# Softmax row sums of a decoder layer: one VectorE reduction in place of GpSimd's fold adds, in a newly planned order

## The edit

The four fold steps of GpSimd and their buffers are gone, and VectorE's sum reads all 64 exponentials of a head. Waits on semaphores that other waits already cover are dropped (two examples stand below), and a few waits that guard buffers are added. The lists of all engines and the PSUM banks come from a new plan; of the lists the cut shows the ends of TensorE's and VectorE's. The fillers are 278 instead of 150.

```diff
@@ GpSimd
-            def do_fold32_0(n):
-                pool.wait_ge(sems["expA0_done"], n + 1)
-                pool.tensor_tensor(fold32(n)[:, 0:8], exp_rows(n)[:, 0:8, 0:32], exp_rows(n)[:, 0:8, 32:64], ALU.add)\
-                    .then_inc(sems["fold32_0_done"], 1)
-            def do_fold16_0(n):
-                pool.wait_ge(sems["fold32_0_done"], n + 1)
-                pool.tensor_tensor(fold16(n)[:, 0:8], fold32(n)[:, 0:8, 0:16], fold32(n)[:, 0:8, 16:32], ALU.add)\
-                    .then_inc(sems["fold16_0_done"], 1)
...
@@ TensorE
             def do_pvA(n):
-                pe.wait_ge(sems["pT0_ready"], n + 1)
                 pe.wait_ge(sems["pT1_ready"], n + 1)
...
-            hold_clock(10, 4)
-            do_h_t(12); do_o_t_B(15); do_down(12); pe.wait_ge(sems["h1_done"], 14); do_yB(15)
-            hold_clock(46, 7)
-            do_xq_t(14); do_h_t(13); do_up1(14); do_up0(14); do_down(13); do_xq_t(15); do_up0(15)
-            pe.wait_ge(sems["fin_ready"], 14); do_up1(15); pe.wait_ge(sems["h1_done"], 16); do_h_t(14)
+            hold_clock(22, 3)
+            do_o_t_B(15); do_down(11); do_yB(15); do_xq_t(13); pe.wait_ge(sems["fin_ready"], 12); do_h_t(12)
+            pe.wait_ge(sems["yD_ready"], 16); do_up0(13); do_up1(13); do_down(12)
+            hold_clock(75, 3)
+            do_xq_t(14); do_up0(14); do_up1(14); do_h_t(13); do_xq_t(15)
+            hold_clock(10, 3)
+            do_down(13); pe.wait_ge(sems["h0_done"], 15); do_up0(15); pe.wait_ge(sems["h1_done"], 15); do_up1(15)
+            hold_clock(34, 7)
+            pe.wait_ge(sems["h0_done"], 16); do_h_t(14)
             hold_clock(15, 7)
...
+            hold_clock(30, 7)
+            pe.wait_ge(sems["fin_ready"], 15); do_h_t(15)
             hold_clock(15, 7)
             do_down(15)
@@ VectorE
             def do_sumA(n):
-                dve.wait_ge(sems["fold16_0_done"], n + 1)
-                dve.wait_ge(sems["fold16_1_done"], n + 1)
-                dve.tensor_reduce(sumA(n)[:], fold16(n)[:], AX.X, ALU.add)\
+                dve.wait_ge(sems["expA1_done"], n + 1)
+                dve.tensor_reduce(sumA(n)[:], probA(n)[:].rearrange("p r (m k) -> p (r m) k", k=S), AX.X, ALU.add)\
                     .then_inc(sems["sumA_ready"], 1)
...
             def do_x1(n):
                 dve.wait_ge(sems["yA_done"], n + 1)
+                if n >= 4:
+                    dve.wait_ge(sems["x1b_ready"], n - 3)
...
             def do_hs1(n):
-                dve.wait_ge(sems["hmax0_done"], n + 1)
                 dve.wait_ge(sems["hmax1_done"], n + 1)
...
+            do_sx2(13); do_xr(13); do_hk(13); do_fin(11); do_x2(14); do_yD(15); do_statsC(14); do_statsD(15)
+            do_mvC(14); do_mvD(15); do_xcC(14); do_uD(15); do_amax(14); do_u0(13); do_h0(13); do_fin(12)
+            do_hmax0(13); do_x2(15); do_u1(13); do_xclip(14); do_h1(13); do_xrecip(14); do_sx(14); do_hmax1(13)
```

More of the change, by code:

```diff
@@ L42, in score_set @@
     return tuple(first + step * k for k in range(PC))
[L47 to L59, removed]
@@ L66 @@
[L66 to L70, removed]
+XT_A = (0, 3, 1, 0, 0, 4, 1, 7, 0, 2, 0, 5, 4, 7, 7, 4)
+QK_1 = (0, 3, 1, 0, 7, 4, 7, 2, 3, 1, 7, 6, 4, 7, 4, 0)
+V_1 = (2, 1, 5, 2, 6, 5, 1, 1, 4, 3, 2, 5, 3, 0, 6, 6)
+SC_A = tuple(score_set(*k) for k in ((4, 1), (2, 1), (1, 1), (1, 1), (0, 1), (2, 1), (4, 1), (4, 1), (4, 1), (3, 1), (3, 1), (0, 1), (2, 1), (0, 1), (1, 1), (3, 1)))
+PT_0 = (5, 5, 1, 4, 1, 0, 0, 3, 0, 1, 6, 2, 1, 4, 3, 2)
@@ new lines @@
+PT_1 = (7, 0, 5, 7, 0, 2, 2, 0, 0, 2, 5, 7, 2, 7, 6, 6)
+PV_A = (7, 0, 5, 6, 0, 2, 2, 0, 0, 0, 5, 7, 5, 7, 6, 6)
+Y_A = (7, 0, 5, 0, 2, 2, 1, 5, 0, 4, 5, 2, 5, 7, 6, 6)
+XT_B = (6, 3, 2, 1, 1, 0, 7, 7, 6, 0, 5, 4, 4, 6, 2, 0)
+Q_2 = (6, 3, 4, 2, 1, 0, 7, 7, 7, 1, 3, 5, 5, 7, 2, 0)
+K_2 = (1, 2, 5, 7, 7, 2, 5, 6, 3, 4, 6, 5, 1, 7, 5, 0)
+V_2 = (4, 7, 1, 6, 2, 1, 6, 7, 1, 5, 5, 0, 7, 6, 7, 0)
+SC_B = tuple(score_set(*k) for k in ((4, 1), (4, 1), (0, 1), (3, 1), (3, 1), (0, 1), (0, 1), (2, 1), (3, 1), (0, 1), (1, 1), (2, 1), (2, 1), (2, 1), (2, 1), (0, 1)))
@@ new lines @@
+PV_B = (1, 2, 4, 7, 4, 7, 6, 2, 2, 5, 5, 0, 1, 6, 2, 5)
+OT_B = (0, 3, 4, 7, 5, 7, 6, 6, 2, 5, 5, 0, 1, 6, 2, 5)
+Y_B = (0, 2, 4, 7, 5, 7, 6, 0, 5, 5, 5, 0, 7, 6, 2, 5)
+XQT = (4, 2, 0, 6, 7, 7, 1, 4, 7, 1, 2, 0, 6, 4, 0, 1)
+UP_0 = ((4, 5), (2, 0), (2, 3), (6, 0), (0, 1), (0, 6), (6, 7), (0, 1), (7, 1), (3, 4), (3, 4), (3, 4), (6, 5), (4, 5), (0, 7), (1, 0))
+UP_1 = ((7, 6), (5, 6), (1, 0), (4, 1), (0, 1), (1, 2), (6, 7), (2, 3), (0, 2), (1, 5), (7, 1), (4, 7), (4, 7), (7, 0), (6, 4), (4, 6))
@@ L73, in decoder_layer @@
+H_T = (7, 1, 4, 5, 7, 6, 5, 6, 2, 6, 5, 6, 6, 5, 0, 0)
+DOWN = (7, 1, 4, 5, 7, 6, 7, 6, 7, 2, 5, 6, 6, 5, 0, 0)
+W_SUM = 5
+BV_T = 2
+BV_Y = 6
 def decoder_layer(nc, xs, ctxT, mask, wq1, wk1, wv1, wo1, wq2, wk2, wv2, wo2, vectors, wgu, wdn,
@@ new lines, in _ @@
+            do_vepsA(5); do_rstdA(5); do_probN0(0); do_probN1(0); do_probN0(1); do_probN1(1); do_x1b(0)
+            do_probN0(2); do_probN1(2); do_vepsA(6); do_rstdA(6); do_x1b(1); do_probN0(3); do_probN1(3)
+            do_vepsA(7); do_rstdA(7); do_vepsB(0); do_rstdB(0); do_vepsB(1); do_rstdB(1); do_probN0(4)
+            do_probN1(4); do_vepsA(8); do_rstdA(8); do_vepsA(9); do_rstdA(9); do_probN0(5); do_probN1(5)
+            do_vepsB(2); do_rstdB(2); do_vepsB(3); do_rstdB(3); do_vepsB(4); do_rstdB(4); do_vepsA(10)
@@ new lines, in _ @@
+            do_probN0(9); do_probN1(9); do_vepsB(8); do_rstdB(8); do_vepsA(14); do_rstdA(14); do_clip(4)
+            do_probN0(10); do_probN1(10); do_vepsD(3); do_rstdD(3); do_x1b(5); do_clip(5); do_vepsC(3)
+            do_rstdC(3); do_vepsB(9); do_rstdB(9); do_vepsD(4); do_rstdD(4); do_vepsA(15); do_rstdA(15); do_x1b(6)
+            do_vepsC(4); do_rstdC(4); do_vepsD(5); do_rstdD(5); do_x1b(7); do_vepsC(5); do_rstdC(5); do_vepsB(10)
+            do_rstdB(10); do_clip(6); do_probN0(11); do_probN1(11); do_clip(7); do_vepsD(6); do_rstdD(6)
@@ new lines, in _ @@
+            do_vepsB(11); do_x1b(8); do_rstdB(11); do_vepsC(6); do_vepsD(7); do_rstdD(7); do_rstdC(6); do_x1b(9)
+            do_probN0(12); do_probN1(12); do_clip(8); do_vepsC(7); do_rstdC(7); do_vepsB(12); do_rstdB(12)
+            do_vepsD(8); do_rstdD(8); do_clip(9); do_x1b(10); do_probN0(13); do_probN1(13); do_vepsD(9)
+            do_rstdD(9); do_vepsC(8); do_rstdC(8); do_vepsB(13); do_rstdB(13); do_clip(10); do_x1b(11)
+            do_vepsC(9); do_rstdC(9); do_probN0(14); do_probN1(14); do_vepsD(10); do_rstdD(10); do_x1b(12)
@@ new lines, in _ @@
+            do_clip(11); do_vepsC(10); do_rstdC(10); do_clip(12); do_vepsB(14); do_rstdB(14); do_vepsD(11)
+            do_rstdD(11); do_probN0(15); do_x1b(13); do_probN1(15); do_vepsD(12); do_rstdD(12); do_vepsC(11)
+            do_rstdC(11); do_clip(13); do_vepsB(15); do_rstdB(15); do_clip(14); do_x1b(14); do_vepsC(12)
+            do_rstdC(12); do_vepsD(13); do_rstdD(13); do_vepsD(14); do_x1b(15); do_rstdD(14); do_clip(15)
+            do_vepsC(13); do_rstdC(13); do_vepsD(15); do_rstdD(15); do_vepsC(14); do_rstdC(14); do_vepsC(15)
@@ L415, in _ @@
+            do_rstdC(15)
         @block.scalar
@@ new lines, in _ @@
+            do_v2_b(3); do_kT1(3); do_kT0(3); do_expB(2); do_tanh0(0); do_tanh1(0); do_pT0(8); do_qbd01(3)
+            do_qbd00(3); do_pT1(8); do_qbd11(3); do_qbd10(3); do_oTA(8); do_xqT(1); do_hr(0); do_oTB(2)
+            do_tanh0(1); do_qT(9); do_tanh1(1); do_hT(0); do_kbd0(9); do_kbd1(9); do_v1_00(9); do_v1_10(9)
+            do_v1_01(9); do_v1_11(9); do_xnT_B(4); do_xnT_A(10); do_v2_a(4); do_v2_b(4); do_qbd01(4); do_qbd00(4)
+            do_qbd11(4); do_qbd10(4); do_hr(1); do_qT(10); do_kbd0(10); do_kbd1(10); do_hT(1); do_expA0(9)
@@ new lines, in _ @@
+            do_expA1(9); do_v1_00(10); do_expB(3); do_v1_10(10); do_v1_01(10); do_v1_11(10); do_xnT_B(5)
+            do_kT1(4); do_kT0(4); do_qbd01(5); do_qbd00(5); do_qbd11(5); do_qbd10(5); do_expA0(10); do_pT0(9)
+            do_pT1(9); do_xqT(2); do_expB(4); do_oTB(3); do_expA1(10); do_oTA(9); do_v2_a(5); do_v2_b(5)
+            do_tanh0(2); do_tanh1(2); do_xnT_B(6); do_xnT_A(11); do_pT0(10); do_kT1(5); do_kT0(5); do_pT1(10)
+            do_qbd01(6); do_qbd00(6); do_expB(5); do_oTA(10); do_qbd11(6); do_hr(2); do_oTB(4); do_qbd10(6)
@@ new lines, in _ @@
+            do_hr(5); do_qbd01(10); do_qbd00(10); do_qbd11(10); do_qbd10(10); do_kbd0(13); do_kbd1(13); do_oTA(12)
+            do_v1_11(13); do_hT(5); do_oTB(8); do_xqT(6); do_kT1(9); do_kT0(9); do_xnT_A(14); do_expB(9)
+            do_tanh0(6); do_qbd01(11); do_qbd00(11); do_qbd11(11); do_qbd10(11); do_xnT_B(12); do_xqT(7)
+            do_expA0(13); do_tanh1(6); do_expA1(13); do_oTB(9); do_tanh0(7); do_qT(14); do_kbd0(14); do_kbd1(14)
+            do_tanh1(7); do_v1_00(14); do_v1_10(14); do_v1_01(14); do_v2_a(10); do_v1_11(14); do_pT0(13)
@@ new lines, in _ @@
+            do_pT1(13); do_hr(6); do_v2_b(10); do_oTA(13); do_kT1(10); do_kT0(10); do_xnT_A(15); do_v2_a(11)
```

(115 more changed lines are left out.)

523 lines of the change are left out of this document (158 added, 365 removed).

## What the kernel has to compute

```python
def _L0_attn_ref(x, Wq, Wk, Wv, Wo):                 # first attention
    q, k, v = (proj(Wq), proj(Wk), proj(Wv))
    att = jnp.einsum('bhqd,bhkd->bhqk', q, k) / jnp.sqrt(jnp.float32(D))
    att = jnp.where(causal, att, -jnp.inf)
    att = jax.nn.softmax(att, axis=-1)
    out = jnp.einsum('bhqk,bhkd->bhqd', att, v)
    return out.transpose(0, 2, 1, 3).reshape(Bsz, Tlen, C) @ Wo.T
...
x = x + _L0_attn_ref(_layernorm(x, axis=-1), ...)
x = x + _L0_xattn_ref(_layernorm(x, axis=-1), ctx_2048, mask_BxS2_ik0, ...)
x = x + _L0_ffn_ref(_layernorm(x, axis=-1), L0_ffn_w_gate_up, L0_ffn_w_down)
```

## The kernel as it stood

| | |
|---|---|
| time, median of 3 (lowest to highest) | 299.45 us (298.6 to 300.34) |
| profiled execution: time, span | 298.17 us, 296.4 us |
| busy: TensorE matmuls, VectorE, ScalarE, GpSimd | 272.2, 251.6, 214.4, 164.7 us |
| the same as shares of the span | 92%, 85%, 72%, 56% |
| chain that ended last, by engine | TensorE 46%, VectorE 31%, ScalarE 9%, GpSimd 6% |
| granted TensorE clock, mean | 0.988 of full speed |

### Its profile

How to read it: one execution, slowest core, us unless ns; L and a number is a source line. 1 busy time by engine, 2 the same in 40 slices (tenths; PEclk the granted TensorE clock), 3 DMA queues, 4 the chain that set the end, 5 groups by cost and what they waited for, 6 DMA issues and landing times.

```text
span 296.4 us, 9353 instructions
## 1 busy us (share of the span) xinstructions
PE 272.2 (92%) x3727; PEld 216.9 (73%) x3744; DVE 251.6 (85%) x696; ACT 214.4 (72%) x469; POOL 164.7 (56%) x279
## 2 busy tenths in 40 slices
PE   6899986999999999999999998999999999998835
PEld 6787675787777777787786877786878768666524
DVE  2489996897999989596988998988898898999991
ACT  2376694869588986967787788787687777785543
POOL 7248779789665746555365473817465385611200
PEclk9999998999999999999999999999999999999998
DMA  6970100000100100020101010001010000000001
GB/s 223 404 314 22 39 20 0 20 20 2 38 21 2 54 20 22 17 56 18 39 2 35 4 38 2 20 20 38 2 37 2 25 15 3 18 3 20 18 20 35
DMA packets 8682, 12.66 MB, mean 43 GB/s; under 512 B 1088, under 2 KB 7232, under 8 KB 8384
## 3 DMA queue, kind: packets, MB, share of 16 engines
q1 hardware_dynamic: 7344, 10.10, 9.9%
q10 hardware_dynamic: 1296, 1.98, 1.9%
HBM read 9.97 MB, written 2.10 MB: 41 GB/s over the span
## 4 chain that ended last, share of the span: by engine, by line
PE 46%; DVE 31%; ACT 9%; issue 7%; POOL 6%; POOLq 0%; DVEq 0%
PE psum L669 12%; PE psum L675 11%; PE psum L681 7%; PE psum L715 4%; PE psum L723 3%; PE psum L697 3%; PE psum L729 3%; DVE negmax L1070 2%; DVE hmax L1232 2%; DVE wabs L1033 2%; ACT hr L588 2%; PE psum L707 2%; DVE hh L1222 2%; DVE hh L1207 1%; DVE x L1151 1%
## 5 line engine op out<-in xcount | busy, mean ns | idle before, releaser
L723 PE MATMUL psum<-wgu_q,xqT 128*128 128x512 bf16 x111 | 28.2, 379 | 2.5 <-issue 0.5
L588 ACT ACTIVATE hr<-hh,codedc,hsc 128x1024 f32<-128x1024 f32 x16 | 19.9, 1245 | 8.2 <-DVE hsc L1257 8.2
L350 POOL TENSOR_SCALAR probB<-expB,hi_all 128x1024 f32<-128x1024 f32 x16 | 18.9, 1181 | 10.6 <-ACT expB L562 10.5
L355 POOL TENSOR_SCALAR vepsD<-mvD 128x1 f32<-128x1 f32 x16 | 6.5, 406 | 29.3 <-DVE mvD L1138 29.1
L1070 DVE TENSOR_REDUCE negmax<-psum 128x16 f32<-128x1024 f32 x16 | 19.4, 1212 | 3.7 <-PE psum L697 3.6
L312 POOL TENSOR_TENSOR fold<-probA 128x256 f32<-128x256 f32 x16 | 11.8, 738 | 16.4 <-ACT probA L488 16.4
L715 PEld LDWEIGHTS psum<-vB,probB 128*64 128x64 f32 x512 | 16.5, 139 | 5.9 <-issue 4.2
L715 PE MATMUL psum<-vB,probB 128*64 128x34 f32 x512 | 18.3, 227 | 2.7 <-issue 2.5
L593 ACT ACTIVATE hT<-psum 128x1024 bf16<-128x1024 int16 x16 | 16.3, 1021 | 5.7 <-PE psum L681 5.6
L723 PEld LDWEIGHTS psum<-wgu_q,xqT 128*128 128x128 bf16 x128 | 11.4, 98 | 12.3 <-ACT xqT L573 0.9
L328 POOL TENSOR_TENSOR probN<-probA,rsumA 128x512 f32<-128x512 f32 x16 | 16.7, 1041 | 6.7 <-DVE rsumA L1092 6.5
(11 more groups left out here) (156 smaller groups left out, 869.3 us busy)
## 6 DMA issues: line engine op xcount, KB each, us to landing
xin<-in_xs SPq DMA_DIRECT2D x16, 128.0 KB, 2.1
wgu_f<-in_wgu SPq DMA_DIRECT2D x1, 2048.0 KB, 13.8
out<-fin SPq DMA_DIRECT2D x16, 128.0 KB, 1.7
ctx_sb<-in_ctxT SPq DMA_DIRECT2D x13, 128.0 KB, 2.0
wdn_f<-in_wdn SPq DMA_DIRECT2D x1, 1024.0 KB, 15.5
vectors_sb<-in_vectors ACTq DMA_DIRECT2D x1, 514.5 KB, 7.9
wk<-in_wk SPq DMA_DIRECT2D x2, 256.0 KB, 5.4
wv<-in_wv ACTq DMA_DIRECT2D x2, 256.0 KB, 5.9
```

Of the source, the lines that this page charges most:

```text
L350: pool.tensor_scalar(probB(n)[:], expB(n)[:], hi_all[:, n:n + 1], E_LO, ALU.min, ALU.max)\
L588: act.activation(hr(n)[:], hh(n)[:], ACT.Identity, bias=codedc[:], scale=hsc(n)[:, 2:3])\
L723: last = pe.matmul(bank(k), x[:, c, :], wgu_q[:, c, f0:f0 + HALF], start=(c == 0), stop=(c == CC - 1))
```

## On the chip

The edit saved 0.52% of the run time.

The kernel after takes 297.67 us, median of 20 runs (295.95 to 298.83), against 299.01 us for the kernel before in the same runs: a ratio of 0.9948, 95% interval 0.993 to 0.9965. It is faster by half a per cent. The forecast was 303 us.

What follows compares the result with a forecast made beforehand. TensorE was taken to set the pace through the middle, VectorE close behind, and the last tiles' dependences the end. 5 us of tail, less 2, plus about 0.5 of VectorE's load: near 3 us more, 303 us, range 296 to 310.

Steps and rivals of the forecast that it cites:

- The body: Up to the last second-attention output: TensorE has hardly any idle time, cannot gain much; VectorE's load adds about 0.5 us.
- TensorE work that moves behind the last yD: TensorE has less of tile 13 in front of the tail: some 2 us taken off.
- VectorE's load: In the body, the part of VectorE's longer sum that shows in the time: about 0.5 us more.
- shorter way from exponential to sum: In the body: TensorE, with hardly any idle time there, cannot gain much from it.
- The cost on VectorE: VectorE's sum goes from 408 to 1212 ns, about 0.80 us a tile, 12.9 us in 16; idle time can hold most.
- The tail: After the last second-attention output: tile 13's whole gate and the start of tile 14's quantiser, about 5 us more.
- The other side: GpSimd's roots come at once, VectorE's waits vanish, body closes up 6 us: about 296 us; faster by over 0.5%: 0.26.
- Dropped waits and fillers: Dropped waits help little, being for things already done; 10.5 us more fillers, mostly in the tail, cost nothing in idle time.

## Looking back

### Why the prediction was wrong

The main cause of the half per cent is that the new order saves more than the one-pass sum (VectorE's sum over all 64 exponentials of a head) costs. With the one-pass sum alone, in the old order, the kernel took 306.83 us, 7.5 us more than before. With the same sum in the new order it takes 297.67 us, 9.1 us less than that. What is left is the measured gain of 1.3 us (1.6 us by these two numbers, as the kernel before stood at 299.01 us in one set of runs and at 299.30 us in the other). On VectorE the 9.1 us are read from the two profiled executions, spans 304.8 and 295.7 us: it is busy 3.2 us less (262.0 to 258.8 us, of which 3.1 us are the residual sum's passes, 713 to 517 ns) and idle 5.9 us less (42.8 to 36.9 us). The new order did not make the gain with GpSimd's fold adds put back: 334.3 us with them right ahead of the products, 310.3 us with them moved to where the trace had room. Which part of the new plan, the lists of which engine or the PSUM banks, gives the 9.1 us was not separated; the dropped waits and the additional fillers (matmuls whose result nobody reads) are not it.

- **The body.** This is the step that failed. The forecast added 5 us of tail, took off 2 us for TensorE work that moves behind the last yD (VectorE's step on the second attention's output of tile 15, with which the tail begins), and added 0.5 us for VectorE's load: in front of that point 1.5 us less. Measured: 5.9 us less. The reason given was that TensorE has hardly any idle time there and cannot gain much from the shorter way from exponential to sum. TensorE's idle time did stay (busy 257.9 of 273.6 us before, 251.7 of 267.75 us after, idle 15.7 and 16.1 us), and 1.7 us of its own work moved behind that point, near the 2 us of the forecast. What the sum left out is VectorE, which closed up as TensorE did. 5.4 us of its work moved from in front of that point to behind it, in the main the same steps that the forecast added to the tail; it took none of them off the body on VectorE. With 5.4 us taken off in place of 2 the sum would have come to about no change. Nor had it a term for VectorE's waits that a new order takes away: VectorE's idle time in front of that point fell from 37.7 to 29.9 us, by 7.8 us, which more than covers the 7.3 us that it has more to do in the whole span. Gone are above all 6.0 us ahead of the inverse of the second attention's row sums and 3.5 us for GpSimd's reciprocal roots ahead of the second residual sum.
- **The shorter way from exponential to sum.** The new order puts the sum 0.8 us behind the exponential (3.9 us before), and the products end 5.1 us behind it (8.3 us before), means over the 16 tiles; with the old order and the one-pass sum they still end 8.8 us behind. This goes with the gain, but that it made the gain is not shown: in the new order with the folds back the products end 6.3 us (folds placed) and 7.2 us (folds ahead of the products) behind, both sooner than before, and these kernels are 11 and 35 us slower than the kernel before.
- **The cost on VectorE.** The forecast was 0.80 us a tile, 12.9 us in all, most of it held by VectorE's idle time, so that only 0.5 us would show. The pass was sized rightly (1208 ns against a forecast 1212). Its price in a given order was not 0.5 us: in the old order the same pass cost 7.5 us, 0.72 us of time for each us of VectorE's busy time, and VectorE's idle time up to the last yD fell by 2.0 us only (37.7 to 35.7). A second such pass in the new order cost 14.05 us, 0.84 for each. In the new order VectorE's idle time did give way to the longer sum, as the forecast said, but because waits went, and not because a longer step fits into them: that part of the sum came out near by luck, and the price of the old order in its place would have made the forecast worse.
- **The tail.** The forecast was 5 us more behind the last yD, from the gate of tile 13 that had moved there. Measured: 27.95 us against 22.80, 5.2 us more. This was right as a size. What misled was to judge the order by it ("its tail is the worse"): steps that move behind a point make the tail longer and the body shorter.
- **The other side.** The forecast's contrary case, a body closed up by 6 us because VectorE no longer waits for GpSimd's roots and a time of 296 us, is close to what came: 5.9 us, 297.67 us. That 5.9 lies so near 6 is in part luck, as most of it is made otherwise. The wait ahead of the residual sum did fall from 3.5 us to none; but with GpSimd as free in the old order that wait stayed at 3.5 us, and in the new order it stayed away with the folds back on GpSimd, so it is the order that took it away, not the free engine.
- **Dropped waits and fillers.** Forecast: the waits help little, the fillers cost nothing where they fill idle time. With all waits put back the kernel took 296.79 us; with 140 fillers instead of 278 it took 297.95 us. Both times agree with the forecast.

Two things stay open. How good folds on GpSimd would be in an order planned for them as carefully was not tried: 310.3 us is an upper bound, and a better order of the old kernel stands untested beside the measured gain. And TensorE's busy time without fillers fell from 259.9 to 253.5 us for the same matmuls; the better mean clock (0.994 against 0.988) is, as an estimate, 0.6% of 260 us or some 1.6 us of it, and as the ends of matmuls are modelled the rest is not read further.

### What to carry to other kernels

What a change of one step costs in the lists as they stand says little of what it is worth in lists planned anew: here plus 7.5 us became minus 1.3. Where a new order moves work behind a point, take it off in front of that point on every engine, and not only on the one that seems to set the pace. Price a longer step by a run that lengthens it, not by the engine's idle time. Where a step gets shorter or loses a helper, look whether its consumer moved up in the list: in the old order it did not, and the products came no sooner.
